# Sandwich block on eight cores: the value products of a chunk's last three key tiles put in one group

## The chip, the cores and the metric

One Trainium2 chip, all eight cores. The batch of 16 sequences is split, two sequences to a core, and every core holds all the weights. The time is that of the slowest core, in microseconds (us) on the device. The engines are PE (TensorE: matrix products), DVE (VectorE), ACT (ScalarE), POOL (GpSimd) and SP (SyncE, which here only issues DMAs).

## The reference

```
x = x + layernorm(attention(layernorm(x)))       # 16 sequences x 1024 tokens x 256
x = x + layernorm(ffn(layernorm(x)))             # 256 -> 1024 -> 256, weights ternary

qkv = x @ W_qkv + b_qkv                          # 16 heads of 16
attn = where(causal, q @ k.T / 4, -inf)
out = (softmax(attn) @ v) @ W_out + b_out

h = relu(x @ quantize(W1).T + b1)
y = h @ quantize(W2).T + b2
```

## The kernel before

A core works through four segments: "opening" (projections of its first sequence), "first" (attention of sequence 0, beside the projections of sequence 1), "last" (attention of sequence 1, beside the output product and feed-forward of sequence 0) and "closing" (the rest of sequence 1). Every engine walks through the same list of items of a segment, so the list is the order of the work on each engine. `trip` builds it: it runs over slots m = 0..191, places one score tile ("st") in each, and adds the other items at the slots that the table `PLAN` gives.

The attention of one group of four heads (g) and one chunk of 512 queries (c) is a unit, written (g, c) here. Its keys come in tiles of 128, one step (s) each. Chunk 0 has four steps, of 512, 384, 256 and 128 query columns (causality cuts the rest). Chunk 1 has eight, five of 512 and then 384, 256 and 128. A step takes four slots, one for each head. Its parts are:

- PE: "st", scores of one head transposed (keys x queries) into one of the three banks `ring_a` (L1362). The rows of `qst` and `kst` stack split factors of q and k, and three further rows carry minus the row maximum.
- ACT: exponential of that bank into the step's buffer `probs` (L1077), of which there are PT = 3.
- POOL: causal mask of the step's diagonal 128 columns ("mask", L1004).
- PE: the value product "pv" (L1378), four matmuls of 17 columns of `v`, one for each head, which lie in four column strips of the array and write four strips of the bank `acc`. It comes PV_LAG = 2 steps behind its step's scores. One pv is followed by other work in every step.

After the last pv of a unit ACT or DVE takes `acc` to `oT` ("take", L1113 or L1270), and PE transposes that ("ot", L1414). The row maxima come from a first pass: PE computes the scores untransposed ("s", L1399) into the banks `ring_d` (four in opening and first, where `facc` is the fourth, three afterwards), DVE reduces them (L1170, `pm`), and PE transposes the split maxima ("nm", L1407). SP then copies them from `nmT` into the last rows of `qst` (`stack_max`, L879). The stacks themselves are 13 DMAs a group and chunk, issued by SP (`stack`: 12 at L809, then `factors` at L801). They may start once the group two before has been read. The first "s" of a group and chunk waits for its stack, the first "st" of a unit for its row of maxima. SP issues in order: half of the stack of (g+1, chunk 1), the maxima of (g, chunk 1), the other half, the maxima of (g+1, chunk 0), the stack of (g+2, chunk 0). `PLAN["last"]["qk", 1]` holds the slots of the q and k projections that feed the stacks of groups 2 and 3 of sequence 1; their low parts are made by POOL (L785).

At the start of a segment both rings begin again at their first bank, and the first use of each bank waits until everything of the segment before has been taken (`free`, `wait_a_free`).

## Time and profile before

| | us |
|---|---|
| median of 3 runs | 424.81 (424.25 to 425.27) |
| the profiled execution | 424.79 |
| its span, first to last instruction, slowest core | 423.2 |
| spans of the eight cores | 417.4 to 423.2 |
| PE busy | 381.6 (90%) |
| DVE busy | 327.7 (77%) |
| ACT busy | 267.6 (63%) |
| POOL busy | 178.9 (42%) |

A busy time is the sum of stretches in which an instruction of the engine ran. Matmuls overlap, so the duration that a PE row gives is longer than what it costs in the queue: the difference of the starts of one group and the next is the cost. A line of a timeline gives start, duration, engine, line, operation and count. The bracket at its end is the idle time ahead of it and what released it.

### The profile page before, as it was taken

Reading aid. Unit: us, or ns where it says so; the run is one execution under the profiler, and the core shown is the slowest. Engines: PE = TensorE matmul, PEld = TensorE weight load, DVE = VectorE, ACT = ScalarE, POOL = GpSimd, SP = SyncE. Lnnn points to the kernel's source line nnn. Section 1 sums busy time; section 2 is a strip of 40 time slices with the busy share of each in tenths; the row PEclk is TensorE's granted clock in tenths of the full one; section 3 lists DMA queues with packets and bytes.
Section 4 is the critical chain, followed back from the end, with each engine's and each line's share of the span. In section 5 each row is a group of like instructions: output and inputs, shape, how many; then the busy total and the mean of one; then the engine's idle time right before and its main releaser. Section 6 shows DMA issues by size and latency. Waiting matters only on the chain.

```text
span 423.2 us, 10933 instructions; the slowest of 8 cores (417.4 to 423.2 us)
## 1 busy us (share of the span) xinstructions
PE 381.6 (90%) x2943; PEld 231.2 (55%) x2943; DVE 327.7 (77%) x705; ACT 267.6 (63%) x586; POOL 178.9 (42%) x274
## 2 busy tenths in 40 slices
PE   6678789999999999999998989999999998797991
PEld 6566444444346455433574445656666652287891
DVE  2969886899999768798878888898877856466663
ACT  1534047766977686686658875855666758648761
POOL 5790215286885624302215634114543335514342
PEclk9989969999999999999999999999999999998997
DMA  6753270022121002202230131024201000100011
GB/s 171 213 119 84 59 184 15 0 77 79 29 58 54 21 8 83 67 1 81 78 102 0 28 87 41 3 78 121 61 3 50 2 3 2 51 2 0 3 51 50
DMA packets 27826, 23.49 MB, mean 56 GB/s; under 512 B 6474, under 2 KB 27402, under 8 KB 27770
## 3 DMA queue, kind: packets, MB, share of 16 engines
q1 hardware_dynamic: 27418, 22.34, 18.8%
q8 instruction: 28, 0.46, 0.5%
q0 software_dynamic: 352, 0.46, 0.5%
q14 instruction: 28, 0.23, 0.2%
HBM read 7.74 MB, written 2.10 MB: 23 GB/s over the span
## 4 chain that ended last, share of the span: by engine, by line
PE 58%; DVE 11%; SPq 9%; issue 7%; POOL 6%; DMA 4%; ACT 4%; DVEq 0%; ACTq 0%; POOLq 0%
PE acc L1378 11%; PE ring_a L1362 11%; PE ring_d L1399 10%; SPq L809 8%; PE ring_a L1493 5%; PE facc L1508 5%; PE ring_d L1322 4%; DVE pm L1170 3%; DMA qst<-factors 3%; PE ring_d L1455 3%; DVE stats L1292 2%; PE facc L1399 2%; POOL rstd L1018 2%; PE ring_d L1439 2%; DMA bqk_col<-L_attn_b_qkv 2%
## 5 line engine op out<-in xcount | busy, mean ns | idle before, releaser
L1077 ACT ACTIVATE probs<-ring_a 128x512 f32<-128x512 f32 (+3 forms) x384 | 168.9, 493 | 83.7 <-PE ring_a L1362 82.3
L1170 DVE TENSOR_REDUCE pm<-ring_d 128x1 f32<-128x512 f32 (+3 forms) x256 | 157.6, 653 | 19.5 <-PE ring_d L1399 18.2
L1362 PE MATMUL ring_a<-qst,kst 99*128 99x512 bf16 (+3 forms) x384 | 120.2, 332 | 3.2 <-ACT probs L1077 2.7
L1399 PE MATMUL ring_d<-kst,qst 128*128 128x128 bf16 (+4 forms) x491 | 93.5, 276 | 9.5 <-DMA qst<-factors 3.3
L1004 POOL TENSOR_SCALAR_AFFINE_SELECT probs<-probs 128x512 f32<-128x512 f32 x64 | 42.3, 662 | 96.3 <-ACT probs L1077 95.4
L1378 PE MATMUL acc<-probs,v 128*17 128x512 f32 (+3 forms) x768 | 80.4, 491 | 0.2
L1399 PEld LDWEIGHTS ring_d<-kst,qst 128*128 128x128 bf16 (+1 forms) x491 | 38.3, 99 | 54.1 <-issue 41.4
L1362 PEld LDWEIGHTS ring_a<-qst,kst 99*128 99x128 bf16 x384 | 36.0, 98 | 43.9 <-issue 33.4
L1170 DVE TENSOR_REDUCE pm<-facc 128x1 f32<-128x512 f32 (+3 forms) x48 | 31.5, 656 | 5.3 <-PE facc L1399 5.1
L1508 PE MATMUL facc<-w2T,h_hi 128*128 128x256 f32 x128 | 30.8, 322 | 3.5 <-DVE h_lo L699 3.0
L677 ACT ACTIVATE r<-ring_a,b_col 128x256 f32<-128x256 f32 x54 | 22.6, 469 | 17.4 <-PE ring_a L1493 16.9
L1015 POOL TENSOR_SCALAR var<-mv 128x2 f32<-128x2 f32 (+1 forms) x20 | 6.4, 321 | 59.5 <-DVE mv L1299 59.3
L699 DVE TENSOR_TENSOR h_lo<-r,h_hi 128x512 fp32r<-128x512 f32 x32 | 24.5, 765 | 5.8 <-ACT h_hi L691 5.6
L1508 PEld LDWEIGHTS facc<-w2T,h_hi 128*128 128x128 f32 x128 | 20.8, 192 | 9.2 <-issue 7.8
L1378 PEld LDWEIGHTS acc<-probs,v 128*17 128x17 f32 x768 | 13.0, 95 | 23.4 <-issue 21.7
L1508 PE MATMUL facc<-w2T,h_lo 128*128 128x256 f32 x128 | 25.5, 280 | 0.0
L1292 DVE BATCH_NORM_STATS2 stats<-y 128x6 f32<-128x256 f32 x48 | 17.9, 416 | 4.8 <-POOL y L712 3.3
L1399 PE MATMUL facc<-kst,qst 128*128 128x128 bf16 (+4 forms) x85 | 18.5, 289 | 1.6 <-DMA qst<-factors 1.0
L1018 POOL TENSOR_TENSOR rstd<-var,half_neg 128x2 f32<-128x2 f32 (+1 forms) x22 | 19.8, 900 | 0.0
L1508 PEld LDWEIGHTS facc<-w2T,h_lo 128*128 128x128 f32 x128 | 19.7, 190 | 0.0
L689 POOL CAST h_hi<-r 128x512 fp32r<-128x512 f32 x16 | 10.2, 639 | 21.4 <-ACT r L677 14.2
L1341 PE MATMUL ring_a<-ident_bf 128*128 128x128 bf16 x205 | 16.4, 241 | 2.3 <-POOL ident_bf L939 2.3
(174 smaller groups left out, 604.3 us busy)
## 6 DMA issues: line engine op xcount, KB each, us to landing
qst<-qc SPq DMA_DIRECT2D x93, 64.0 KB, 3.1
kst<-kc SPq DMA_DIRECT2D x92, 64.0 KB, 3.0
xin<-x SPq DMA_DIRECT2D x4, 512.0 KB, 5.1
xin<-x SPq DMA_DIRECT2D x2, 1024.0 KB, 6.3
out<-y SPq DMA_DIRECT2D x3, 512.0 KB, 3.4
y<-L_ffn_W SPq DMA_DIRECT2D x1, 1024.0 KB, 9.6
vst<-L_attn_W_qkv SPq DMA_DIRECT2D x6, 128.0 KB, 6.3
hat_y<-L_ffn_W SPq DMA_DIRECT2D x1, 512.0 KB, 10.4
```

The costliest lines, as they stand in the source:

```text
L677: op = nc.scalar.activation(dst, src, ACT.Relu, bias=bias)
L699: ops.tensor_tensor(h_lo[:, u % HB, :, :], r[:, u % RB, :, :], h_hi[:, u % HB, :, :].bitcast(F32), ALU.subtract).then_inc(h_lo_done, 1)
L809: eng.dma_start(dst, src[heads, term, cols]).then_inc(done, 16)
L1004: nc.gpsimd.affine_select(out=diag, in_=diag, compare_op=ALU.is_ge, fill=0.0, base=0, pattern=[[0, GROUP], [1, P]], channel_multiplier=-1) ...
L1018: nc.gpsimd.tensor_tensor(rstd[:, e, 0:t], var[:, e, 0:t], half_neg[:, 0:t], ALU.pow).then_inc(ln_sems["rstd"][k], 1)
L1077: nc.scalar.activation(probs[seg.step(g, s) % PT][:, j, off:BANK], bank[:, off:BANK], ACT.Exp, scale=SCALE).then_inc(a_taken, 1)
L1170: nc.vector.tensor_reduce(pm[:, k0 // BANK, i, js[0]:js[-1] + 1], bank[:, 0:w * len(js)].rearrange("p (j w) -> p j w", w=w), AX_X, ALU.max ...
L1292: op = nc.vector.bn_stats(stats[:, e, i, :], src[:, t0 + i, :])
L1362: nc.tensor.matmul(bank[:, off:BANK], kst[g % 2][0:ROWS, j, P * kt:P * (kt + 1)], qst[g % 2][0:ROWS, c, j, off:BANK], start=True, stop=Tru ...
L1378: mm = nc.tensor.matmul(acc[QUAD * j:QUAD * j + HD + 1, off:BANK], v[:, kt, GROUP * (g % NG) + j, 0:HD + 1], probs[seg.step(g, s) % PT][:, ...
L1399: mm = nc.tensor.matmul(bank[:, n * w + x0:n * w + x1], qst[g % 2][0:rows, i // CT, j, P * (i % CT):P * (i % CT + 1)], kst[g % 2][0:rows, ...
L1508: mm = nc.tensor.matmul(facc[:, D * t:D * (t + 1)], h[:, u % HB, i, P * t:P * (t + 1)], w2T[:, f, :], start=(f == 0 and n == 0 and t == 0) ...
```

## The change

- The three narrow value products of a unit (384, 256 and 128 columns; steps 1 to 3 of chunk 0, 9 to 11 of chunk 1) follow each other as one group, in the middle of the next unit's second step, behind its second "st". Before, they stood at the ends of the unit's own last step and of the next unit's first two. The other products stay.
- The last step of a chunk (128 columns) writes its probabilities into the first 128 columns of the buffer of the step before it, which leaves these free. The wait of a step's first exponential is for the products of the buffer three back.
- The rings go on across segments with the same number of banks, and the first use of a bank waits for the last user of that bank (`last_user`).
- SP issues the whole stack of (g+1, chunk 1) ahead of the maxima of (g, chunk 1), except where g is 1. This moves four DMAs of maxima behind six or seven DMAs of a stack.
- In "last", two of four projections for groups 2 and 3 move from slots 33 and 36 to 30 and 34.

```diff
+SHARING_STEPS, SHARED = (CHUNK_STEPS[0] - 1, sum(CHUNK_STEPS) - 1), 128
@@
-        ("qk", 1): (27, 33, 36, 37),
+        ("qk", 1): (27, 30, 34, 37),
@@
             items.append(("st", g, s, j))
+            if j == GROUP // 2 - 1 and p >= PV_LAG:
+                items += value_products(*sequence[p - PV_LAG], in_threes=True)
+            elif j == GROUP // 2 - 1 and name == "last":
+                items += value_products(-1, p - PV_LAG + last_steps, in_threes=True)
             if j == GROUP - 1:
                 items.append(("mask", g, s))
                 if p >= PV_LAG:
-                    items.append(("pv", *sequence[p - PV_LAG]))
+                    items += value_products(*sequence[p - PV_LAG])
                 elif name == "last":
-                    items.append(("pv", -1, p - PV_LAG + last_steps))
-        elif m < PV_LAG:
-            items.append(("pv", -1, m - PV_LAG + last_steps))
+                    items += value_products(-1, p - PV_LAG + last_steps)
+        elif m == 0:
+            items += value_products(-1, last_steps - 1, in_threes=True)
@@
+def value_products(g, s, in_threes=False):
+
+    if in_threes:
+        return [("pv", g, s - 2), ("pv", g, s - 1), ("pv", g, s)] if s in SHARING_STEPS else []
+    return [] if {s, s + 1, s + 2} & set(SHARING_STEPS) else [("pv", g, s)]
@@
+    BUFFER_OF, STEPS_UP_TO = [], []
+    for name in ("first", "last"):
+        for _, s in unit_steps(ORDER[name]):
+            if s not in SHARING_STEPS:
+                STEPS_UP_TO.append(0)
+            BUFFER_OF.append(len(STEPS_UP_TO) - 1)
+            STEPS_UP_TO[-1] = len(BUFFER_OF)
@@
         def place(self, what, item, buffers):
-            return self.index[what][item] % buffers
+            return (self.index[what][item] + self.start(what)) % buffers
+        def last_user(self, what, item, buffers):
+            n = self.index[what][item]
+            if n >= buffers:
+                return self, list(self.index[what])[n - buffers]
+            if self.name == NAMES[0]:
+                return None
+            front, place = self.front(), self.place(what, item, buffers)
+            banks = DR[front.name] if what == "d" else buffers
+            users = [user for user in front.index[what] if front.place(what, user, banks) == place]
+            return (front, users[-1]) if users else None
@@
-                            before = STACKS if g == 0 and not has_c else STACKS // 2
+                            before = STACKS // 2 if g == 1 else STACKS
@@
-                        if j == 0:
-                            need(act, pv_step, seg.step(g, s) - PT + 1)
+                        if j == 0 and s not in SHARING_STEPS and seg.buffer(g, s) >= PT:
+                            act.wait_ge(pv_step, STEPS_UP_TO[seg.buffer(g, s) - PT])
@@
-                                                  probs[seg.step(g, s) % PT][:, j, off:BANK], start=(kt == 0), stop=(kt == CT * (c + 1) - 1))
+                                                  probs[seg.buffer(g, s) % PT][:, j, columns(s, off)], start=(kt == 0), stop=(kt == CT * (c + 1) - 1))
```

PE's queue in segment "first", from unit (1, 0) to unit (1, 1), before. `acc` rows are value products, `ring_a` rows scores, `oT` the transposes of a finished unit:

```order
L1362 MATMUL ring_a0<-qst1,kst1 128x128
L1378 MATMUL acc<-probs1,v 17x384 x4
L1399 MATMUL ring_d2<-kst0,qst0 128x384
...
L1362 MATMUL ring_a0<-qst1,kst1 128x512
L1362 MATMUL ring_a1<-qst1,kst1 128x512
L1378 MATMUL acc<-probs2,v 17x256 x4
L1362 MATMUL ring_a2<-qst1,kst1 128x512
...
L1362 MATMUL ring_a2<-qst1,kst1 128x512
L1378 MATMUL acc<-probs0,v 17x128 x4
```

The same place in the changed kernel:

```order
L1425 MATMUL ring_a1<-qst1,kst1 128x512
L1425 MATMUL ring_a2<-qst1,kst1 128x512
L1425 MATMUL ring_a0<-qst1,kst1 128x512
L1441 MATMUL acc<-probs2,v 17x384 x4
L1441 MATMUL acc<-probs0,v 17x256 x4
L1441 MATMUL acc<-probs0,v 17x128 x4
L1425 MATMUL ring_a1<-qst1,kst1 128x512
```

The product of 384 columns has moved behind six score tiles of the next unit, and three groups have become one. There are 95 groups of value products in PE's queue before and 64 after; the number of products is the same.

SP's queue at the stack of (3, chunk 1) in "first", before, with the row of maxima (`nmT`) of (2, chunk 1) between the two halves:

```order
L809 DMA qst1<-qc 16x4x512
L809 DMA kst1<-kc 16x4x512
L879 DMA qst0<-nmT 3x16x128
L809 DMA qst1<-qc 16x4x512
L809 DMA kst1<-kc 16x4x512
```

The same in the changed kernel:

```order
L866 DMA qst1<-qc 16x4x512
L866 DMA kst1<-kc 16x4x512
L858 DMA qst1<-factors 3x16x128
L936 DMA qst0<-nmT 3x16x128
L936 DMA qst1<-nmT 3x16x128
```

The maxima of (2, chunk 1) have moved behind the last DMA of the stack, `factors`, and stand directly ahead of those of (3, chunk 0).

## Rows read from the trace of the kernel before

**Rows 1.** The page: busy time of PE; the chain that ended last

```profile
PE 381.6 (90%) x2943; PEld 231.2 (55%) x2943; DVE 327.7 (77%) x705; ACT 267.6 (63%) x586; POOL 178.9 (42%) x274
PE 58%; DVE 11%; SPq 9%; issue 7%; POOL 6%; DMA 4%; ACT 4%; DVEq 0%; ACTq 0%; POOLq 0%
```

**Rows 2.** Timeline of PE around a value product: start, duration, line, operation

```profile
203.31 0.33 PE L1362 MATMUL ring_a<-qst,kst 99*128 99x384 bf16 x1
203.48 0.33 PE L1399 MATMUL ring_d<-kst,qst 96*128 96x256 bf16 x2
...
204.23 0.33 PE L1362 MATMUL ring_a<-qst,kst 99*128 99x384 bf16 x1
204.49 0.41 PE L1378 MATMUL acc<-probs,v 128*17 128x128 f32 x8
```

**Rows 3.** Timeline of PE: value products alone, and two that follow each other

```profile
201.99 0.63 PE L1378 MATMUL acc<-probs,v 128*17 128x256 f32 x8
...
366.95 0.84 PE L1378 MATMUL acc<-probs,v 128*17 128x384 f32 x8
367.72 0.66 PE L1439 MATMUL ring_d<-ident,hat_y 128*128 128x128 f32 x4
368.30 0.85 PE L1378 MATMUL acc<-probs,v 128*17 128x256 f32 x16
```

**Rows 4.** Timeline of PE, then of DVE, at the start of "first"

```profile
55.54 1.22 PE L1399 MATMUL ring_d<-kst,qst 96*128 96x256 bf16 x5 [1.53 <-DVE pm L1170]
...
54.39 1.01 DVE L1170 TENSOR_REDUCE pm<-ring_d 128x1 f32<-128x384 f32 x2
56.13 1.62 DVE L1170 TENSOR_REDUCE pm<-ring_d 128x1 f32<-128x384 f32 x3 [0.73 <-PE ring_d L1399]
```

**Rows 5.** Windows: busy PE, PEld, DVE, ACT, POOL; then PE's granted clock, DMA share, GB/s

```profile
56.00:59.00 3.00, 3.00 (x10) 1.14 (x8) 2.81 (x5) 1.03 (x2) 0.00 (x0) 0.50 0.95 292
```

**Rows 6.** Timeline of SP: DMAs of stacks and rows of maxima

```profile
125.29 0.57 SPq L809 DMA_DIRECT2D qst<-qc  x1
...
139.49 0.75 SPq L801 DMA_DIRECT2D qst<-factors  x1
...
166.71 0.57 SPq L809 DMA_DIRECT2D qst<-qc  x1
...
171.83 0.76 SPq L879 DMA_DIRECT2D qst<-nmT  x1
...
176.40 0.75 SPq L801 DMA_DIRECT2D qst<-factors  x1
...
209.03 0.75 SPq L801 DMA_DIRECT2D qst<-factors  x1
```

**Rows 7.** Timeline of PE: the four waits for a stack

```profile
141.91 0.38 PE L1399 MATMUL ring_d<-kst,qst 96*128 96x512 bf16 x1 [0.87 <-DMA qst<-factors]
...
178.73 0.38 PE L1399 MATMUL facc<-kst,qst 96*128 96x512 bf16 x1 [0.78 <-DMA qst<-factors]
...
201.22 0.62 PE L1399 MATMUL ring_d<-kst,qst 128*128 128x128 bf16 x8 [0.59 <-DMA qst<-factors]
...
249.51 0.38 PE L1399 MATMUL ring_d<-kst,qst 128*128 128x128 bf16 x4 [1.60 <-DMA qst<-factors]
```

**Rows 8.** Timeline of PE: first scores of (2,1), (3,1) in "first", (0,1) in "last"

```profile
137.69 0.59 PE L1362 MATMUL ring_a<-qst,kst 99*128 99x512 bf16 x2
...
177.56 0.39 PE L1362 MATMUL ring_a<-qst,kst 99*128 99x512 bf16 x1
...
210.61 0.82 PE L1362 MATMUL ring_a<-qst,kst 99*128 99x512 bf16 x3
```

**Rows 9.** Timeline of POOL, then of SP, at the stack of (2,0) in "last"

```profile
237.60 1.15 POOL L785 TENSOR_TENSOR kc<-rest,kc 128x512 bf16<-128x512 f32 x1
...
238.83 0.61 SPq L809 DMA_DIRECT2D qst<-qc  x1
```

**Rows 10.** Timeline of ACT: four exponentials in a row

```profile
191.07 2.07 ACT L1077 ACTIVATE probs<-ring_a 128x512 f32<-128x512 f32 x4 [0.72 <-PE ring_a L1362]
```

More of the change, by code:

```diff
@@ L443, in step, with buffer @@
             return self.ib * NG * NS + (self.steps[g, s] if g >= 0 else g * NS + s)
+        def buffer(self, g, s):
+            return BUFFER_OF[self.step(g, s)]
         def diagonal(self, g, s):
@@ L622, in transformer_block, with columns @@
         normed = {k: sem(f"normed_{k}") for k in "XAYFay"}
+        def columns(s, first, last=BANK):
+            shift = BANK - SHARED if s in SHARING_STEPS else 0
+            return slice(first - shift, last - shift)
         def ln_count(seg, ln, d, piece):
@@ L654, in wait_a_free @@
         def wait_a_free(eng, seg, claim):
[L656 to L661 removed]
+            last = seg.last_user("a_claim", claim, AR)
+            if last:
+                wait_a_taken(eng, last[0], *last[1])
         def relu(eng, seg, item):
@@ L1000, in work @@
                             off = P * kt - BANK * c
-                            diag = probs[seg.step(g, s) % PT][:, :, off:off + P]
+                            diag = probs[seg.buffer(g, s) % PT][:, :, columns(s, off, off + P)]
                             wait_a_taken(pool, seg, "st", g, s, GROUP - 1)
@@ L1072, in work @@
                         bank = ring_a[seg.place("a_claim", item, AR)]
-                        if j == 0:
-                            need(act, pv_step, seg.step(g, s) - PT + 1)
+                        if j == 0 and s not in SHARING_STEPS and seg.buffer(g, s) >= PT:
+                            act.wait_ge(pv_step, STEPS_UP_TO[seg.buffer(g, s) - PT])
                         act.wait_ge(a_full, seg.done("a", *item))
-                        nc.scalar.activation(probs[seg.step(g, s) % PT][:, j, off:BANK], bank[:, off:BANK], ACT.Exp,
+                        nc.scalar.activation(probs[seg.buffer(g, s) % PT][:, j, columns(s, off)], bank[:, off:BANK], ACT.Exp,
                                              scale=SCALE).then_inc(a_taken, 1)
@@ L1314, in _, with wait_d_free @@
             pe.wait_ge(const_pool, N_CONST)
+            def wait_d_free(seg, item):
+                last = seg.last_user("d", item, DR[seg.name])
+                if last:
+                    pe.wait_ge(d_taken, last[0].done("d_take", *last[1]))
             def rows_product(bank, i, lhs_hi, lhs_lo, cols, w_hi, w_lo, f0, lo_taken):
@@ L1331, in work @@
                         bank = ring_d[seg.place("d", item, DR[seg.name])]
[L1332 removed]
+                        wait_d_free(seg, item)
                     elif kind in ("st", "hid0", "wT"):
```

17 lines of the change are left out of this document (10 added, 7 removed).

## Prediction

> **What bounds the kernel now.** I read the page first: PE is busy for 381.6 of 423.2 us, and PE holds 58% of the chain that ended last, SP's queue 9% [rows 1]. So the queue of PE sets the pace, and what interrupts it is next. In the timeline of PE a group costs the distance to the next start. Then I read the waits of PE between 60 and 350 us. The largest are four waits for a stack, 0.87, 0.78, 0.59 and 1.60 us [rows 7]. The reader should see both: a dense queue, in which any saved time counts, and a few places where SP decides when PE goes on, in which it doesn't.
>
> **Removed: changes between products and the rest.** A score tile of 384 columns costs 203.48 - 203.31 = 0.17 us when a score follows, and 204.49 - 204.23 = 0.26 when a value product follows [rows 2]: 0.09 to go in. Two products in a row last 0.85 us, the first of them (256 columns) alone 0.63 [rows 3], so the 128 columns behind it cost 0.22, which makes 0.66 for 384 columns. Alone, a product of 384 columns costs 367.72 - 366.95 = 0.77 to the next start [rows 3]: 0.11 to come out, 0.12 with the nearest other groups. One group fewer saves 0.21 us. There are 95 groups before and 64 after, 31 fewer, two at each end of a unit: 31 x 0.21 = 6.5 us of PE's queue, 0.42 at each of 15 ends and 0.2 at the last. Bounds: 0.11 (only the way out) to 0.21 each, 3.4 to 6.5. I take the upper end, as the row with two in a row shows no rest.
>
> One rule speaks against this. The Trainium skill (TensorE: Matmul & The Clock Gate, Part 3, What overlaps and what doesn't) says that a weight load runs under a matmul in flight only where the row group differs. The four strips here share all rows, so by that rule a product inside a group would still show its loads; the sum would then be nearer 3.4 than 6.5. The measured row speaks for the full saving.
>
> **Removed: the wait at the start of "first".** PE stands 1.53 us until DVE has taken every bank, and DVE then stands 0.73 [rows 4]. With each bank waiting for its own last user PE runs ahead and DVE goes on. The clock of PE is 0.50 in the window behind it, the lower of its two levels, 1.2 GHz [rows 5]. The gain is DVE's 0.73 at least, and PE's 1.53 at most; I take 1.2, since a part of the slow window should go too.
>
> **Moved: the rows of maxima behind the stack, and the products behind the unit's first scores.** A stack that started at 166.71 had its last DMA, `factors`, issued at 176.40, with 0.76 us for the maxima between [rows 6], and PE's waiting product ran at 178.73 [rows 7], 2.3 after that issue. So the stack takes 9.7 us of SP without the maxima (176.40 + 0.75 - 166.71 - 0.76), and a row of maxima behind it arrives some 12.0 us after the stack's start. The price of such a row is not seen alone; between 0 (it would land with the stack's last DMA) and these 2.3 us I take 2.3, as `factors` has the same shape. PE meets the unit's first score earlier than before, since the product of 384 columns, 0.77 + 0.09 = 0.86, now comes later. Place by place, in shifts of PE (negative is earlier):
>
> - Ends at 68, 91 and 102 us: the first would save 0.42 but arrives ahead of its maxima, estimate -0.1. The others lie in a chain of two stacks that SP issues back to back, and save nothing.
> - Ends at 125 and 137: -0.84. The wait of 0.87 at 141.91 goes, as `factors` no longer stands behind the maxima (issued at 139.49 [rows 6]). New: the row of maxima arrives at 125.29 + 12.0 = 137.3, PE at 137.69 - 0.42 - 0.86 = 136.4 [rows 8], +0.9. Sum -0.8.
> - Ends at 167 and 177: -0.84, and -0.78 for the wait at 178.73. New: the row arrives at 166.71 + 12.0 = 178.7, where it was issued at 171.83 before [rows 6]. PE is there at 177.56 - 0.42 - 0.86 = 176.3 [rows 8], +2.4. Sum +0.8.
> - Ends at 200 and 211: the stack of (1, 0) is issued when it was, so the product at 201.22 stays. The row for (0, 1) arrives when SP has ended the stack: 209.03 + 0.75 - 0.76 = 209.0 [rows 6], + 2.3 = 211.3. The first score stood at 210.61 [rows 8], +0.7. The product of 384 columns then comes behind it, +0.86 - 0.42. Sum +1.1.
> - End at 244: -0.42. The stack of (2, 0) in "last" starts at 238.83, right behind the low part of `kc` on POOL, which ends at 238.75 [rows 9]. That part is made three slots earlier now and stands ahead of a normalisation's work, so the stack starts earlier by more than the 1.60 us that PE waits for it at 249.51. Sum -2.0.
> - End at 258: PE's first "s" of (2, 1) is again tied to SP, and the product moves behind it: +0.4.
> - Ends at 292, 305 and 320: -1.3. Nothing waits there. The end at 349: 0, my estimate, since no first-pass scores are left there and PE only waits for exponentials. The last one: -0.1.
>
> With the start, -1.2 - 0.1 - 0.8 + 0.8 + 1.1 - 2.0 + 0.4 - 1.3 - 0.1 = **-3.2 us**.
>
> **Added: a wait on ACT.** The first exponential of a unit's second step now waits for the product of 384 columns, as its buffer is the one of that product. Behind it on ACT stand the other exponentials, takes of `acc` and the conversions of projections. PE issues that product after two scores, so ACT stands for about 0.66 + 0.2. Four exponentials take 2.07 us [rows 10], 0.52 each; PE has the products of 256 and 128 columns, 0.65 us, and the third score to fill the gap, and three banks. So most is covered; for the ends where a take or a conversion follows I add +0.2 in all. If the cover is gone, up to 0.4 an end reaches PE. The take itself can start earlier, as its product is done half a step sooner: nothing counted. The masks on POOL have half a step less and stay hidden behind the first two products.
>
> **Forecast.** 424.79 (the profiled execution, 1.6 above its span and equal to the median of 424.81) - 3.2 + 0.2 = 421.8 us.
>
> **Rivals.** *ACT becomes the bound at the ends (slower).* The 0.86 us that ACT stands is passed on. Place: the third and fourth score of each unit's second step, on `ring_a`. At 0.4 us over 15 ends, 6 us: 424.79 - 3.2 + 6 = 427.6. It decides from 0.21 an end on, where it eats the 3.2. For it: 0.52 us an exponential is three times the 0.17 of a narrow score on PE, so ACT doesn't catch up where scores stand alone. Against it: the 0.65 us of products. Chance 0.16.
> *The gain reaches the end.* The rows of maxima land soon after their issue and the queues of SP move up with PE, so the new waits (0.9, 2.4 and most of 1.1) are gone: about 4.5 less, 417.3. Chance 0.14.
> *No change.* Half of the ACT price, or one fall of PE's clock. In the row a wait of 1.53 us is followed by a window at 0.50, and the wait that I expect at 176.3 is 2.4 us long. Six microseconds at half clock lose three: 424.8. With one more such fall, behind the wait at 211, it is 427.8. Against it: behind the 1.60 us at 249.51 [rows 7] I take no fall. Chance 0.09 for one, 0.02 for two. The Trainium skill (TensorE: Matmul & The Clock Gate, Part 1) states that an idle array is gated to half its clock, and that activity gives it back; by it the longer waits would be the danger, and the trace agrees at the start of "first" (0.50).
>
> **How the numbers follow.** Forecast, 419 to 424: 0.59. Gain to the end: 0.14. No change, 424 to 425.6: 0.09. Slower: 0.16 + 0.02. Some 0.2% (0.85 us) is what a measurement of this kernel can tell from no change. So faster 0.73, same 0.09, slower 0.18. The range takes in the two neighbours and half of the outer cases: 417.8 to 426.0.
>
> **What would show it.** In the profile after: products of 384, 256 and 128 columns as one group of 24 matmul records, 1.4 to 1.5 us to the next start; no wait for DVE at the start of "first" and a clock near 1.0 there; no wait for `factors` at the places of 141.9 and 249.5; new waits of PE for a DMA of `nmT` ahead of the first scores of (2, 1), (3, 1) and (0, 1); ACT waiting for products of PE for some 0.8 us at each end. The forecast is wrong if PE waits for ACT for more than 3 us in the two attention segments, or if the rows of maxima arrive in time.

## The result, and the profile after

The changed kernel is slower: 429.65 us (median of 4 runs, 428.89 to 430.39) against 424.87 for the kernel before in the same session, a ratio of 1.0102 with a 95% interval of 1.0077 to 1.0127. The prediction was 421.8 us, in a range from 417.8 to 426.0. Times below are medians of all executions of a kernel; the ratios leave out the executions that fell in the chip's slower state, so two kernels are compared by their ratios. The profiled execution took 428.89 us, its span is 427.3 us on the slowest core, core 2. In the new file the exponentials are line 1134 (1077 before), the scores 1425 (1362), the value products 1441 (1378), the first-pass scores 1462 (1399), the reductions 1227 (1170).

The page of the changed kernel: busy time, the chain that ended last, and the group of the exponentials.

```profile
PE 380.7 (89%) x2943; PEld 232.9 (55%) x2943; DVE 325.8 (76%) x705; ACT 266.7 (62%) x586; POOL 179.6 (42%) x274
PE 61%; SPq 10%; DVE 8%; issue 7%; DMA 5%; ACT 4%; POOL 3%; ACTq 0%; DVEq 0%; POOLq 0%
...
L1134 ACT ACTIVATE probs<-ring_a 128x512 f32<-128x512 f32 (+3 forms) x384 | 169.4, 495 | 92.2 <-PE ring_a L1425 70.4
```

PE is busy for 0.9 us less than in [rows 1], and DVE and ACT for no longer than there. The span has grown by 4.1 us of standing. The waits of the changed kernel (engine, what waits, for whom: us in all, times, the longest) name two that are new:

```profile
DVE pm L1227 <- PE ring_d L1462: 23.0, 36, 1.6
ACT probs L1134 <- PE acc L1441: 20.7, 15, 2.5
...
PE ring_a L1425 <- DMA qst<-nmT: 3.8, 4, 1.9
```

ACT stands 20.7 us for value products, 1.4 us at each of 15 ends of a chunk. The kernel before has no such wait. PE stands for rows of maxima, and DVE stands longer for PE than before (23.0 against 18.2 us). Two stretches of PE's timeline in the changed kernel (start, duration, operation, in brackets the idle time ahead of it), the first behind the end at 65 us, the second the end at 92 us:

```profile
65.23 0.40 PE L1462 MATMUL ring_d<-kst,qst 96*128 96x128 bf16 x4
67.58 0.38 PE L1425 MATMUL ring_a<-qst,kst 99*128 99x512 bf16 x1 [1.94 <-DMA qst<-nmT]
...
91.76 0.22 PE L1425 MATMUL ring_a<-qst,kst 99*128 99x128 bf16 x1
91.95 0.38 PE L1462 MATMUL facc<-kst,qst 96*128 96x512 bf16 x1
92.18 0.38 PE L1425 MATMUL ring_a<-qst,kst 99*128 99x512 bf16 x1
...
92.63 0.38 PE L1425 MATMUL ring_a<-qst,kst 99*128 99x512 bf16 x1
...
93.23 0.38 PE L1425 MATMUL ring_a<-qst,kst 99*128 99x512 bf16 x1
...
93.83 0.38 PE L1425 MATMUL ring_a<-qst,kst 99*128 99x512 bf16 x1
...
95.03 0.33 PE L1425 MATMUL ring_a<-qst,kst 99*128 99x384 bf16 x1
95.28 1.49 PE L1441 MATMUL acc<-probs,v 128*17 128x384 f32 x24
96.70 0.34 PE L1425 MATMUL ring_a<-qst,kst 99*128 99x384 bf16 x1
97.22 1.03 PE L1425 MATMUL ring_a<-qst,kst 99*128 99x384 bf16 x3 [0.18 <-ACT probs L1134]
98.21 0.62 PE L1462 MATMUL ring_d<-kst,qst 128*128 128x128 bf16 x8
```

The group of 24 records is there, and the next start is 96.70 - 95.28 = 1.42 us behind its own, as forecast from [rows 2, 3]. But the three scores behind it need 98.21 - 97.22 = 0.99 us, 0.33 each, where such a score takes 0.17 [rows 2]: they come at the pace of ACT, whose exponentials start 0.38 us apart and have just begun again. ACT in the same place:

```profile
92.65 2.25 ACT L1134 ACTIVATE probs<-ring_a 128x512 f32<-128x512 f32 x4 [0.30 <-PE ring_a L1425]
96.58 1.64 ACT L1134 ACTIVATE probs<-ring_a 128x384 f32<-128x384 f32 x4 [1.68 <-PE acc L1441]
98.08 0.63 ACT L1170 ACTIVATE oT<-acc 128x512 f32<-128x512 f32 x1
```

The start of "first" went as described. There is no wait for DVE above 0.3 us, and the clock is 1.00 where it was 0.50 in [rows 5]. Windows of the changed kernel (the two numbers behind the length are PE's busy time and its granted clock):

```profile
56.00:59.00 3.00, 2.92 (x15) 1.00 0.71 175
...
68.00:71.00 3.00, 2.95 (x19) 0.69 0.02 5
71.00:74.00 3.00, 3.00 (x31) 0.74 0.00 0
...
353.00:356.00 3.00, 2.24 (x10) 0.98 0.01 3
356.00:359.00 3.00, 3.00 (x27) 0.50 0.01 3
```

**Where it goes.** The transposes of the maxima on PE are marks that both kernels pass. Their times, as medians over the eight cores, in us, and the shift of three kernels against the kernel before ("rings" and "one by one" are the first two experiments):

```
before   changed   rings only   one by one
 43.29   +0.16     +0.01        -0.07
 64.25   -1.40     -1.75        -1.77
 83.94   +0.14     -1.48        -1.17
107.62   +1.25     -1.42        -1.27
140.84   +1.14     -1.75        -1.89
185.49   +1.59     -1.88        -1.67
213.49   +2.57     -1.42        -1.47
250.67   +3.18     -1.26        -2.60
290.17   +3.67     -1.28        -2.54
343.66   +4.04     -1.10        -2.58
```

The gain of the start is there at 64 us and gone at 84; the loss then grows in small pieces. Small pieces at many places point to the ends of the chunks.

**A measure for an end.** I take the distance on PE from a chunk's last score of 128 columns (where a timeline puts several in one row, from the start of that row) to the first value product of 512 columns in the next chunk. All three moved products lie in between in every kernel. These 15 stretches are summed, each as the median over the eight cores; those behind a chunk 0 and behind a chunk 1 stand apart. The kernels follow below; the ratio is to the kernel before.

```
kernel                          behind 0  behind 1   sum   time us  ratio (95% interval)
before                            84.5      60.1    144.6   424.87
e1  rings only                    84.9      60.4    145.3   423.57  0.9969 (0.9945 to 0.9994)
e2  one by one                    85.0      58.8    143.8   421.87  0.9941 (0.9912 to 0.9969)
e10 two, behind the scores        85.1      59.2    144.3   422.98  0.9942 (0.9921 to 0.9964)
e4  two, in mid-step              84.7      60.1    144.9   423.36  0.9969 (0.9950 to 0.9989)
e5  one by one, ACT held          86.2      59.8    146.0   425.14  1.0013 (0.9992 to 1.0033)
e7  three, half a step earlier    87.6      61.9    149.5   429.34  1.0117 (1.0095 to 1.0140)
e12 first product later, alone    89.8      59.9    149.8   428.92  1.0078 (1.0049 to 1.0107)
e9  three, one score earlier      88.4      61.7    150.1   428.53  1.0076 (1.0054 to 1.0099)
e11 first two in a row            89.5      60.8    150.3   428.20  1.0065 (1.0043 to 1.0087)
changed                           88.2      63.7    152.0   429.65  1.0102 (1.0077 to 1.0127)
e6  late, not in a row            89.5      63.6    153.1   431.79  1.0177 (1.0152 to 1.0202)
```

From e2 to the changed kernel these stretches grow by 8.2 us, and the time by 6.8 by the ratios (7.8 by the medians). So the stretches behind the ends are enough to hold the whole loss.

### The profile page after: what moved, and what is told of

Same layout as the page of the kernel before. It is cut to its first block, busy times and chain, and to the rows that moved or that the text cites. A ratio compares the mean times of both kernels' runs of the same rounds, so it can differ in the third digit from the quotient of the medians.

```text
span 427.3 us, 10914 instructions; the slowest of 8 cores (422.8 to 427.3 us)
## 1 busy us (share of the span) xinstructions
PE 380.7 (89%) x2943; PEld 232.9 (55%) x2943; DVE 325.8 (76%) x705; ACT 266.7 (62%) x586; POOL 179.6 (42%) x274
## 4 chain that ended last, share of the span: by engine, by line
PE 61%; SPq 10%; DVE 8%; issue 7%; DMA 5%; ACT 4%; POOL 3%; ACTq 0%; DVEq 0%; POOLq 0%
PE acc L1441 14%; PE ring_a L1425 13%; PE ring_d L1462 10%; SPq L866 9%; PE ring_a L1556 5%; PE facc L1571 5%; PE ring_d L1385 4%; PE ring_d L1518 3%; DMA qst<-nmT 3%; DVE pm L1227 2%; DMA bqk_col<-L_attn_b_qkv 2%; PE ring_d L1502 2%; PE facc L1462 2%; DVE stats L1349 1%; PE ring_d L1477 1%
## 5 line engine op out<-in xcount | busy, mean ns | idle before, releaser
L1462 PE MATMUL ring_d<-kst,qst 96*128 96x512 bf16 (+4 forms) x484 | 92.3, 275 | 7.2 <-DVE pm L1227 2.3
L1441 PE MATMUL acc<-probs,v 128*17 128x512 f32 (+3 forms) x768 | 76.1, 500 | 0.4 <-issue 0.2
L1462 PEld LDWEIGHTS ring_d<-kst,qst 96*128 96x128 bf16 (+1 forms) x484 | 37.1, 98 | 47.8 <-issue 35.8
L1441 PEld LDWEIGHTS acc<-probs,v 128*17 128x17 f32 x768 | 16.5, 98 | 27.9 <-issue 24.4
L1075 POOL TENSOR_TENSOR rstd<-var,half_neg 128x2 f32<-128x2 f32 (+1 forms) x22 | 19.8, 900 | 0.0
L1462 PE MATMUL facc<-kst,qst 96*128 96x128 bf16 (+4 forms) x92 | 17.9, 272 | 1.1 <-DVE pm L1227 0.5
```

Source lines behind the costliest of these rows:

```text
L1441: mm = nc.tensor.matmul(acc[QUAD * j:QUAD * j + HD + 1, off:BANK], v[:, kt, GROUP * (g % NG) + j, 0:HD + 1], probs[seg.buffer(g, s) % PT][ ...
L1462: mm = nc.tensor.matmul(bank[:, n * w + x0:n * w + x1], qst[g % 2][0:rows, i // CT, j, P * (i % CT):P * (i % CT + 1)], kst[g % 2][0:rows, ...
```

## The experiments

The theories came one after another. A: the row of products costs, since ACT waits for it and hands the wait on to PE. B: the order of the stacks and the plan cost, the row gains. D: three products in a row delay the scores behind them. E: what decides is when ACT's exponentials of the second step can flow, by buffer or by scores. F: at its old place the first product is hidden in time that PE stands anyway. C, in the text of e2, is A and B half and half, and G, in those of e13 and e14, is the contrary of F.

The diffs are shortened: the same edit in the branch for segment "last", and what goes with it at the start of a segment, are left out. They are against the changed kernel, but for e1 (against the kernel before), e5 and e8 (against e2) and e13 and e14 (against e2 and e12).

**e1. The rings alone.** The kernel before, with the three new functions `start`, `front` and `last_user`, and their two users:

```diff
-            n = seg.index["a_claim"][claim]
-            if n < AR:
-                need(eng, a_taken, seg.base["a_act"])
-                need(eng, a_taken_dve, seg.base["a_dve"])
-            else:
-                wait_a_taken(eng, seg, *list(seg.index["a_claim"])[n - AR])
+            last = seg.last_user("a_claim", claim, AR)
+            if last:
+                wait_a_taken(eng, last[0], *last[1])
...
-                        need(pe, d_taken, seg.free("d", "d_take", item, DR[seg.name]))
+                        wait_d_free(seg, item)
```

> The kernel before with only the rings going on from one segment into the next: no product is moved, no buffer shared, the stacks and the plan of the query and key products as they were. The prediction gave this part 1.2 us (0.7 to 1.5): 423.6 us, with no wait of TensorE for the buffers at the start of first and a granted clock near 1.00 there. Theory 'the start gains, the rest loses': the same, 422 to 424. Rival 'the gain of the start is eaten by the next wait, for the row of maxima of unit (1,0)': 424.6 to 425.0, and TensorE waits 1 to 2 us for that row near 67 us.

Measured 423.57 us, ratio 0.9969, 1.3 us faster. The marks above are 1.4 to 1.8 us earlier from 64 us to 213 us. The rings keep their gain when nothing else is changed.

**e2. Products one by one.**

```diff
     if in_threes:
-        return [("pv", g, s - 2), ("pv", g, s - 1), ("pv", g, s)] if s in SHARING_STEPS else []
-    return [] if {s, s + 1, s + 2} & set(SHARING_STEPS) else [("pv", g, s)]
+        return []
+    return [("pv", g, s)]
```

> The changed kernel with the value products of a chunk's last three steps back at their three old places; the shared buffer, the rings, the order of the stacks and the plan of query and key products stay as changed. Theory A (the grouped products are what costs: ScalarE waits for them 1.4 us at each end, and that wait is handed on to TensorE): the loss goes although each end has two more switches, and the time is 422.5 to 425. Theory B (the stacks, the rows of maxima behind them and the plan of query and key products cost, the grouping itself gains 3 to 6 us): 431 to 434, slower than the changed kernel. Theory C (both, half and half): 428.

Measured 421.87 us (420.72 to 424.58), ratio 0.9941. Theory A's value: the loss goes when the products are put back, and the rest of the change is a gain. Near 100 us the same end reads like this on PE and, below, on ACT:

```profile
92.66 0.22 PE L1425 MATMUL ring_a<-qst,kst 99*128 99x128 bf16 x1
92.81 0.84 PE L1441 MATMUL acc<-probs,v 128*17 128x384 f32 x8
93.58 0.39 PE L1462 MATMUL facc<-kst,qst 96*128 96x512 bf16 x1
93.81 0.38 PE L1425 MATMUL ring_a<-qst,kst 99*128 99x512 bf16 x1
...
94.25 0.38 PE L1425 MATMUL ring_a<-qst,kst 99*128 99x512 bf16 x1
...
94.69 0.38 PE L1425 MATMUL ring_a<-qst,kst 99*128 99x512 bf16 x1
...
95.13 0.38 PE L1425 MATMUL ring_a<-qst,kst 99*128 99x512 bf16 x1
...
95.44 0.62 PE L1441 MATMUL acc<-probs,v 128*17 128x256 f32 x8
...
97.84 0.41 PE L1441 MATMUL acc<-probs,v 128*17 128x128 f32 x8
...
98.58 0.62 PE L1462 MATMUL ring_d<-kst,qst 128*128 128x128 bf16 x8
```

```profile
94.29 2.07 ACT L1134 ACTIVATE probs<-ring_a 128x512 f32<-128x512 f32 x4 [1.03 <-PE ring_a L1425]
96.95 1.64 ACT L1134 ACTIVATE probs<-ring_a 128x384 f32<-128x384 f32 x4 [0.59 <-PE ring_a L1425]
98.44 0.63 ACT L1170 ACTIVATE oT<-acc 128x512 f32<-128x512 f32 x1
```

From the last narrow score to the eight products of 128 columns it is 98.58 - 92.66 = 5.92 us here, and 98.21 - 91.76 = 6.45 in the changed kernel, though PE saves there the price of two switches: the three products take 0.77 + 0.56 + 0.34 = 1.67 us alone and 1.42 in a row. ACT takes `oT` 5.78 us behind that score here, 6.32 in the changed kernel.

**e3. The old order of the stacks.**

```diff
-                            before = STACKS // 2 if g == 1 else STACKS
+                            before = STACKS if g == 0 and not has_c else STACKS // 2
```

> The changed kernel with the old order of the stack transfers on SyncE's queue (4 parts, the row of maxima, 5 parts, for every unit but the first). Theory A (ScalarE's wait for the grouped products is the loss): the time stays within 1 us of 429.65. Theory B (rows of maxima that wait behind a whole stack make TensorE wait before the first scores of a unit, 3.8 us in all): 426 to 428, with those waits down to under 1 us. The prediction's own reading, that the reordering saves waits for a stack: 431 to 432, with the wait for the key factors near 249 us back.

Measured 430.68 us, ratio 1.0133 (1.0109 to 1.0158). Theory B falls: the new order of SP's queue isn't the loss. A gain of 1 us from it would be the prediction's way, but it isn't shown, as the two intervals overlap.

**e4. The last two in the middle of the second step.** The first product goes back to its old place, and so ACT finds its buffer free.

```diff
-        return [("pv", g, s - 2), ("pv", g, s - 1), ("pv", g, s)] if s in SHARING_STEPS else []
-    return [] if {s, s + 1, s + 2} & set(SHARING_STEPS) else [("pv", g, s)]
+        return [("pv", g, s - 1), ("pv", g, s)] if s in SHARING_STEPS else []
+    return [] if {s, s + 1} & set(SHARING_STEPS) else [("pv", g, s)]
```

> The changed kernel with the first of each chunk's last three products back at its old place, and only the last two (which share a buffer) in the middle of the next chunk's second step. ScalarE's exponentials of that second step write the buffer that the first of the three reads, so they have no wait for the group left; one of the two saved switches at each end is given back. Theory A (that wait is the loss): ScalarE's wait for products falls from 20.7 us to under 10 and the time to 423.5 to 426. Theory B (stacks and rows of maxima): the switch given back costs up to 3 us, 430 to 432.

Measured 423.36 us. ACT's wait for products is gone. That agrees with theory A, and it also hides the point that decided in the end: with the wait, the first product had gone back as well. And one switch fewer at each end, 3 us of PE's queue, brought nothing against e2 (0.9969 against 0.9941, intervals overlap).

**e5. ACT held for longer.**

```diff
+                        width = 64 if j == 0 and s in (1, CHUNK_STEPS[0] + 1) else BANK - off
+                        for at in range(off, BANK, width):
+                            op = nc.scalar.activation(probs[seg.buffer(g, s) % PT][:, j, columns(s, at, at + width)], bank[:, at:at + width],
+                                                      ACT.Exp, scale=SCALE)
+                        op.then_inc(a_taken, 1)
```

> The kernel with the products one by one (421.87 us), and on ScalarE the first exponential of the second step of each chunk written as pieces of 64 columns, 8 in place of one of 512 and 6 in place of one of 384: by the rows for 128 and 512 columns (0.278 and 0.603 us) that holds ScalarE about 1.0 us longer at each of the 16 places, where the changed kernel made it wait 1.38 us. Nothing moves on TensorE. Theory A (a stop of ScalarE there reaches the end): 425 to 428. Rival D (three products in a row delay the scores behind them, the stop of ScalarE is covered): 421.5 to 422.5.

Measured 425.14 us, ratio 1.0013 (0.9992 to 1.0033), 3 us above e2. The value is theory A's, the dose is not. In the timeline of ACT

```profile
92.96 1.96 ACT L1136 ACTIVATE probs<-ring_a 128x64 f32<-128x64 f32 x9 [0.30 <-PE ring_a L1428]
```

six pieces of 64 columns and three exponentials of 384 take 1.96 us, where four of 384 take 1.64 in e2. The hold is 0.3 us there, not 1.0, as the pieces overlap, and ACT's busy time rises by 5.4 us (267.0 to 272.4). So about half of a hold of ACT in this place reaches the end (3.1 of 5.4 us). ACT is close to the path behind an end.

**e6. As late, but not in a row.**

```diff
-            if j == GROUP // 2 - 1 and p >= PV_LAG:
-                items += value_products(*sequence[p - PV_LAG], in_threes=True)
+            if j >= GROUP // 2 - 1 and p >= PV_LAG:
+                items += value_products(*sequence[p - PV_LAG], in_threes=True)[j - 1:j]
```

> The changed kernel with the three products not in a row: the first stays in the middle of the next chunk's second step, the second follows behind that step's third score and the third behind its fourth. ScalarE's wait for the first stays as it is, the saved switches are given back. Theory A: no faster than the changed kernel, 430 to 434. Rival D (the row of three is what delays): 423 to 426.

Measured 431.79 us, ratio 1.0177 against 1.0102, 2 to 3 us above the changed kernel. The row itself isn't the loss, so rival D falls as it was put.

**e7. The row half a step earlier.** The three follow the next chunk's first step.

```diff
-            if j == GROUP // 2 - 1 and p >= PV_LAG:
-                items += value_products(*sequence[p - PV_LAG], in_threes=True)
...
                     items += value_products(*sequence[p - PV_LAG])
+                if p >= PV_LAG - 1:
+                    items += value_products(*sequence[p - PV_LAG + 1], in_threes=True)
```

> The changed kernel with the three products in a row, but at the end of the next chunk's first step, half a step earlier. The exponentials of the second step then find their buffer free, both switches at each end stay saved; the third product may come before its mask is done. Theory A: 419 to 423, if TensorE's new waits for the mask stay under 0.3 us at an end; with 0.5 us each, 425 to 428. Rival D: 427 or more with no waits of TensorE for the mask.

Measured 429.34 us. This is the run that brings theory A down. No exponential waits for a product here, no mask holds PE, two switches are saved at every end, and the kernel is as slow as the changed one. ACT stands all the same, but for scores:

```profile
94.58 2.25 ACT L1134 ACTIVATE probs<-ring_a 128x512 f32<-128x512 f32 x4 [0.30 <-PE ring_a L1425]
98.42 1.64 ACT L1134 ACTIVATE probs<-ring_a 128x384 f32<-128x384 f32 x4 [1.59 <-PE ring_a L1425]
```

**e8. The old plan for the query and key products, on e2.**

```diff
-        ("qk", 1): (27, 30, 34, 37),
+        ("qk", 1): (27, 33, 36, 37),
```

> The kernel with the products one by one (421.87 us) and the old plan for the query and key products in last (27, 33, 36, 37). The prediction credited the new plan, with the stack that follows from it, with most of 2.0 us near 244 us: then 423 to 424. The trace of the changed kernel shows a new wait of VectorE for the rest near 240 us: if the plan loses, 420.5 to 421.5.

Measured 422.61 us, ratio 0.9949 (0.9932 to 0.9966), against 0.9941 for e2. The difference can't be told from none. The new plan is worth far less than the 2.0 us that it was given together with the stack behind it.

**e9. The row one score earlier.**

```diff
-            if j == GROUP // 2 - 1 and p >= PV_LAG:
+            if j == 0 and p >= PV_LAG:
```

> The changed kernel with the row of three one score earlier, right behind the first score of the next chunk's second step. Theory A (the length of ScalarE's wait for the products decides): ScalarE's wait for the group falls by about 0.5 us an end (one score and one first-pass score less ahead of the group) and the time by 2 to 4 us, to 426 to 428. Theory E (what decides is when ScalarE's run of exponentials of the second step can flow, whether it is held by the buffer or by scores that stand behind 1.42 us of products; then any place of a row of three ahead of these scores costs the same, 0.4 to 0.5 us an end): 428.5 to 430.5, and the take of ScalarE starts 6.2 to 6.3 us behind the last 128-wide score, as in the changed kernel (6.32) and with the row half a step earlier (6.23), against 5.78 with the products one by one.

Measured 428.53 us, ratio 1.0076. It lies at the lower edge of theory E, near the changed kernel (1.0102, intervals overlap). ACT's wait for products fell by more than half, from 19.8 to 8.9 us as the median of the eight cores, and 1 us of the loss went. How long ACT waits for the group isn't what decides.

**e10. Two in a row behind the second step's scores.**

```diff
-        return [("pv", g, s - 2), ("pv", g, s - 1), ("pv", g, s)] if s in SHARING_STEPS else []
-    return [] if {s, s + 1, s + 2} & set(SHARING_STEPS) else [("pv", g, s)]
+        return [("pv", g, s - 1), ("pv", g, s)]
+    return [] if s + 1 in SHARING_STEPS else [("pv", g, s - 1), ("pv", g, s)] if s in SHARING_STEPS else [("pv", g, s)]
```

> The changed kernel with the products as follows: the first of the three back at its old place, the other two in a row at the end of the next chunk's second step, behind its four scores. Theory E: no product stands ahead of the second step's scores any more but the first, ScalarE's run starts 0.3 us or more earlier than with the products one by one, and one switch of 0.21 us an end is saved: the take 5.4 to 5.6 us behind the last 128-wide score, and the time 418.5 to 421, faster than every kernel so far. Theory 'a row of products costs wherever it is': 423 to 425, as with the two in the middle of the step (423.36).

Measured 422.98 us, ratio 0.9942, the same as e2's 0.9941. It is not the faster kernel that theory E asked for. The group of the value products on PE, here and in e2:

```profile
L1437 PE MATMUL acc<-probs,v 128*17 128x512 f32 (+3 forms) x768 | 78.1, 495 | 0.1
```

```profile
L1441 PE MATMUL acc<-probs,v 128*17 128x512 f32 (+3 forms) x768 | 80.8, 494 | 0.2
```

The products take 2.7 us less of PE, and the time stays: 0.9942 against 0.9941.

**e11. The first two in a row.** The first product moves behind the next chunk's first step, to the second.

```diff
-        return [("pv", g, s - 2), ("pv", g, s - 1), ("pv", g, s)] if s in SHARING_STEPS else []
-    return [] if {s, s + 1, s + 2} & set(SHARING_STEPS) else [("pv", g, s)]
+        return []
+    return [] if s + 2 in SHARING_STEPS else [("pv", g, s - 1), ("pv", g, s)] if s + 1 in SHARING_STEPS else [("pv", g, s)]
```

> The changed kernel with the first two of the three products in a row at the end of the next chunk's first step, the third alone at its old place. Against the products one by one nothing more stands ahead of the second step's scores (the first product moves from ahead of the first step's scores to behind them), and one switch an end is saved. Theory E: 420 to 422, the take 5.5 to 5.8 us behind the last 128-wide score. Theory 'a row of products costs wherever it is': 423 to 425.

Measured 428.20 us, ratio 1.0065. Theory E falls with it: nothing more stands ahead of the second step's scores than in e2. What e11 shares with every kernel that is slower than the one before by more than 2 us, and with no other, is that the product of 384 columns is gone from its place behind the chunk's last score.

**e12. The first product later, nothing else.** It stands alone in the middle of the next chunk's first step.

```diff
-            if j == GROUP // 2 - 1 and p >= PV_LAG:
-                items += value_products(*sequence[p - PV_LAG], in_threes=True)
+            if j == GROUP // 2 - 1 and p >= PV_LAG - 1:
+                items += value_products(*sequence[p - PV_LAG + 1], in_threes=True)
...
-        return [("pv", g, s - 2), ("pv", g, s - 1), ("pv", g, s)] if s in SHARING_STEPS else []
-    return [] if {s, s + 1, s + 2} & set(SHARING_STEPS) else [("pv", g, s)]
+        return [("pv", g, s - 2)] if s in SHARING_STEPS else []
+    return [] if s + 2 in SHARING_STEPS else [("pv", g, s)]
```

> The kernel with the products one by one (421.87 us) and one thing changed: the first of a chunk's last three products, that of 384 columns, no longer stands right behind the chunk's last score but in the middle of the next chunk's first step, alone; the second and the third stay at their old places. No row of products, no wait of ScalarE for a product, no switch saved. All slow variants so far (428.2 to 431.8 us) have this product moved off its old place, all fast ones (421.9 to 423.4 us) have it there. Theory F (at its old place the product lies where TensorE has to wait anyway, for the row of maxima of the next unit or for ScalarE and VectorE to empty buffers, and moved behind the next scores it is added to the path): 426 to 429, and TensorE waits for the rows of maxima again. Theory E (only the row of products behind which the second step's scores stand costs): 421.5 to 423.

Measured 428.92 us, ratio 1.0078 (1.0049 to 1.0107). By the ratios this is 5.8 us above e2, where the changed kernel is 6.8 above it. By the stretches it is 6.0 of 8.2 us, and they say where the rest lies: at the first fourteen ends e12 loses 5.9 us and the changed kernel 6.2, at the last one 0.1 and 2.0. Theory F says why, and the end at 65 us shows it. First e2, then e12, on PE:

```profile
66.27 0.84 PE L1441 MATMUL acc<-probs,v 128*17 128x384 f32 x8
67.04 0.40 PE L1462 MATMUL facc<-kst,qst 128*128 128x128 bf16 x4
67.27 0.40 PE L1462 MATMUL ring_d<-kst,qst 96*128 96x128 bf16 x4
69.22 0.38 PE L1425 MATMUL ring_a<-qst,kst 99*128 99x512 bf16 x1 [1.55 <-DMA qst<-nmT]
```

```profile
64.46 0.40 PE L1463 MATMUL ring_d<-kst,qst 96*128 96x128 bf16 x4
67.93 0.59 PE L1426 MATMUL ring_a<-qst,kst 99*128 99x512 bf16 x1 [3.08 <-DMA qst<-nmT]
68.31 0.63 PE L1463 MATMUL ring_d<-kst,qst 96*128 96x128 bf16 x4
68.74 0.63 PE L1426 MATMUL ring_a<-qst,kst 99*128 99x512 bf16 x1
69.30 1.48 PE L1442 MATMUL acc<-probs,v 128*17 128x384 f32 x8
```

In e2 the product runs while the row of maxima is on its way. In e12 PE stands for that time, and the product comes behind, at the lower of the two clock levels (0.50 from 68 to 71 us), in 1.42 us instead of 0.77. These are the slowest cores of both; as the median of the eight cores PE waits 1.0 us here in e2 and 1.8 in e12, and in e12 four of them have a window at 0.64 or less here, in e2 one. Behind the eight ends of a chunk 0 the measure grows by 4.8 us, behind the seven of a chunk 1 by 1.1.

**e13 and e14. The first product made thin, at either place.** The same edit on e2 and on e12:

```diff
+                        at = BANK - P // 4 if s + 2 in SHARING_STEPS else off
                         for j in range(GROUP):
-                            mm = nc.tensor.matmul(acc[QUAD * j:QUAD * j + HD + 1, off:BANK], v[:, kt, GROUP * (g % NG) + j, 0:HD + 1],
-                                                  probs[seg.buffer(g, s) % PT][:, j, columns(s, off)], start
+                            mm = nc.tensor.matmul(acc[QUAD * j:QUAD * j + HD + 1, at:BANK], v[:, kt, GROUP * (g % NG) + j, 0:HD + 1],
+                                                  probs[seg.buffer(g, s) % PT][:, j, columns(s, at)], start
```

> The kernel with the products one by one (421.87 us), in which the first of a chunk's last three products works on 32 of its 384 columns only (this part of the computation is left out): its place, its waits and its switch stay, but it takes about 0.25 us instead of 0.77 us of TensorE's queue (the one of 128 columns takes 0.34 us to the next start), some 0.5 us less at each of 16 places, 8 us in all. Theory F (at its old place the product is hidden behind waits that are there anyway): the time falls by 0 to 3 us, to 419 to 422. Theory G (it is on the path there as well, and the place further back costs for another reason): 414 to 416.

> The kernel with the first product half a step later (428.92 us), with the same 32 of 384 columns computed (the same part of the computation is left out). Theory F (at the later place each product is on the path with its whole length): the time falls by 6 to 8 us, to 421 to 423. Theory G: by as much as at the old place.

e13 took 423.92 us, ratio 0.9957 (0.9942 to 0.9972), against 0.9941 for e2: taking eleven twelfths of the product's columns away at the old place brings nothing. e14 took 425.29 us, ratio 0.9980 (0.9957 to 1.0004), against 1.0078 for e12: the same cut at the later place brings about 4 us, less than the 6 to 8 expected. The stretches behind the ends say the same: from e2 to e13 they go from 143.8 to 143.3 us, from e12 to e14 from 149.8 to 144.0. So the product is hidden at its old place, and about half of it is on the path half a step later (4.2 of some 8 us by the ratios, 5.8 by the stretches).

Where the time freed in e13 goes shows in its trace: from 50 us on PE waits 7.1 us for stacks and rows of maxima, as the median over the cores, against 2.4 in e2. Its mean granted clock is lower too, 0.977 against 0.982 over all cores and executions. By my estimate from these shares that is some 5 us more at half clock, 2 us lost, so a part of what the cut could have brought went there.

## Why the prediction was wrong

**The step that failed** is the one on the products moved behind the unit's first scores. It took the product of 384 columns to be on the path at its old place, so that moving it would bring PE 0.86 us sooner to what follows. It charged the move only where a row of maxima was due, and set the rest of each end at a plain -0.42 us for two switches. e12 gives the price of that move by itself, some 6 us over 15 ends, 0.4 each, and e13 shows that the product cost next to nothing where it stood. At its old place the product fills time in which PE would stand: for the row of maxima, as at 66 us, or for the engines that empty the banks. The second kind shows in the changed kernel at 92 us. There the four scores of the first step start at 92.18, 92.63, 93.23 and 93.83, up to 0.60 us apart, where e2 has 0.44 (93.81, 94.25, 94.69, 95.13). Here it is DVE that holds PE. Each of these scores follows a first-pass score, whose bank DVE has to clear; DVE reduces without a pause from 91.72 to 97.05 us, one reduction of 512 columns every 0.60 us. In e2 the product's 0.77 us give DVE that time; here they come on top later. No view lists these stands, as each is only some 0.16 us and the recorded durations of the matmuls cover it. From a unit's first score of 512 columns to its fourth it is 3.3 us more in the changed kernel than in e2, summed over the 15 ends (medians over the cores).

**Switches, 6.5 us.** The size is right, and the runs don't give it back. At the end near 92 us the row takes 1.42 us against 1.67, and each way in cost 0.09, together the 0.43 forecast; the time of products fell by 4.7 us (80.8 in e2 to 76.1). The full saving inside a group was there, as the row with two in a row had said, and the weight loads of the strips did not show. But e10 saves one switch an end and ends level with e2, e4 too saves one and isn't faster. PE's queue is not what ends last behind an end; that it sets the pace was read from the share of the chain, an average over the kernel. And the prediction's list of PE's waits, "the largest are four waits for a stack", left out two that DVE ends, one of them at an end where it says that nothing waits:

```profile
227.22 0.38 PE L1399 MATMUL ring_d<-kst,qst 96*128 96x512 bf16 x1 [1.07 <-DVE rest L1230]
291.31 0.33 PE L1399 MATMUL ring_d<-kst,qst 96*128 96x256 bf16 x2 [0.71 <-DVE pm L1170]
```

**The start, -1.2 us.** Right: -1.3 in e1, and the marks say 1.4 to 1.8.

**The waits for stacks and maxima.** The waits for `factors` of 141.9 and 249.5 are gone, as forecast. Those for rows of maxima came for (3, 1) in "first", as forecast (1.12 us at 179.66, for 2.4), but not for (2, 1), nor for (0, 1) in "last". In their place PE waits 1.94 us for (0, 1) and 0.47 for (1, 1) in "first" (67.58 and 103.70), and 0.31 for (3, 0) in "last" (310.21). A row lands about as the nearest `factors` said or later: the score that waits starts 2.58 us behind its issue (65.00 to 67.58) and 2.35 (177.31 to 179.66) instead of 2.3. At (2, 1) and at (0, 1) in "last" the rows are issued at 136.09 and 209.41 us, 1.1 and 0.4 later than forecast, and still are in time, since PE had lost time by then: it comes to these scores at 138.86 instead of 136.4, and at 213.22. The first end, rated -0.1, is one of the two dearest: 1.5 us between the marks of 64 and 84 us.

**The plan of the query and key products with the stack of (2, 0), -2.0 us.** Too large. In e2, which has both, the marks gain 1.1 us between 213 and 251 us, and the plan alone can't be told from nothing (e8).

**ACT's wait, +0.2 us.** Mis-sized twice: it is 1.4 us an end, not 0.86, and a hold of ACT there passes on about half (e5), not next to nothing. Still it is not the main cause: e7, e11 and e12 have no such wait and lose 5.3 to 7.5 us against e2 by the ratios. The rival "ACT becomes the bound at the ends" had the side and nearly the size (427.6), but its mechanism, the wait passed on, is at most the smaller part. Its sign, more than 3 us of PE waiting for ACT's exponentials, was just reached and says little: 3.1 us, against 2.7 in the kernel before.

**The clock.** The rival of a clock that falls is true for two places. Behind the wait at 67.58 the granted clock is 0.69 and 0.74 in the windows shown (two other cores fall there too, five stay at 1.00), and behind the last end it is 0.50 from 356 to 359 us. There PE had three scores with waits of 0.48 and 0.41 us for ACT and no product between them, and the row of three then took

```profile
355.62 2.59 PE L1441 MATMUL acc<-probs,v 128*17 128x384 f32 x24
```

2.53 us to the next start (358.15) instead of 1.42. Five of the eight cores show 0.81 or less in a window from 350 to 359 us, e2 shows 1.00 from 344 to 356 on all. This end costs 2.0 us of the 8.2 (8.61 against 6.66). On the three cores whose clock stays it takes 7.38, so 0.7 us are the change's own and 1.2 to 1.5 the clock's. The Trainium skill (TensorE: Matmul & The Clock Gate, Part 1, What's actually happening) ties half the clock to an idle array. The place at 67.58 agrees, behind 1.94 us of waiting; at the last end PE had short stands only. The prediction looked for the fall at 176 and 211 us.

**What stays open.** How the 6 us of e12 divide between the rows of maxima, the banks and the clock was not taken apart by a run. Its trace shows 2.3 us more of waiting for rows of maxima than that of e2 (4.45 against 2.11, medians over the cores). That e14 stays 1.4 us above e13 (1.0 by the ratios) may be the thin product's own fixed time and switch, or noise, as the intervals overlap. Nor did a run show why e6 is 2 us slower than the changed kernel; its two switches more at each end, 6 us of PE's queue, would be enough.

e2 and e10 beat both kernels, at 0.994 of the kernel before. They keep the rings, the shared buffer, and the changed order of the stacks and plan, and leave the first product in its place.

## What to carry to other kernels

A piece of work that is moved has two prices, its cost at the new place and the cover it gave at the old one; ask what the engine would do in the gap that it leaves, since an engine that stands there again gives back what was saved. Time saved in the queue of the busiest engine counts only where that queue ends last: measure the stretch around the edit and not the chain's share over the whole kernel. And an experiment that takes a suspected wait away should move nothing else: e2 and e4 put the product back along with the wait, and seemed to prove a cause that e7 and e12 took away.

## What was not expected of the hardware

Instructions of 64 columns on ACT start much closer to each other than their recorded length: each is recorded at 248 ns, yet they start 104 ns apart, and six of them and three of 384 columns fit into 1.96 us. Cutting an exponential of 384 columns into six pieces cost 0.3 us, not 1. And the clock fell behind short stands too: from 353 to 356 us the waits of PE are 0.48 and 0.41 us, it is busy for 2.24 of 3 us, and the next 3 us are at 0.50, which made a group of 1.42 us one of 2.53. Two other cores of the same run are busy for 2.11 and 2.00 of 3 us at this end, and their clock stays at 1.00; what separates them no run shows.
